# Half of each expert's down product in three products of fp16 halves

## The chip, the cores and the metric

One core of one Trainium2 chip runs the whole program. The metric is the device time of one execution in microseconds (us), taken as the median of several executions. Engines go by their names in the profile: PE (matrix products; PEld is its weight load), ACT (ScalarE), DVE (VectorE), POOL (GpSimd), SP (the queue that issues most loads).

## What is computed

The program is one layer of a small vision tower with 1152 tokens of 192 channels: a patch embedding, an attention without softmax over a scan, and a mixture of experts. Only the experts matter here. Each of 16 experts takes the 144 tokens that score highest for it, and

```
gate = silu(einsum('ecd,efd->ecf', xg, Wg))          # 192 -> 768
up   = einsum('ecd,efd->ecf', xg, Wu)                # 192 -> 768
out  = einsum('ecf,edf->ecd', gate * up, Wd)         # 768 -> 192, the down product
y    = zeros.at[topk_ids].add(out * topk_score)      # scattered back
```

All inputs and outputs are fp32. The result is `h + y + shared`.

## The kernel before

The last stage runs over the experts e = 0 to 15; every engine has its own instruction stream, written out by hand, and semaphores tie them. The hidden axis of 768 is six chunks m of 128; q = 0 is chunks 0 to 2 and q = 1 chunks 3 to 5.

The gate and up weights are already split: ACT writes the fp16 high half of 2048 times the weight (`high_part`, part "G" of 1536 columns and part "R" of 768), DVE the fp16 remainder (`low`), one expert ahead of its use. Each fp32 product there is three fp16 products (high*high, high*low, low*high). The down product is plain fp32: six chunks into 128 output rows (L1358) and six into the other 64, put by turns into the upper and lower half of the columns of PE (L1363).

PE's order for an expert is: `up(e,0)`, `down(e-1)`, `xg_in(e+1)` (turning gathered tokens), `up(e,1)`. Inside `up(e,1)`, between its gate and its up products, stand `rows(e-1)` (L1373, L1374), which turn the finished down product of the expert before and wait for `y_out(e-1)` of ACT (L628).

ACT's order is: `gates(e,0)` (silu, L632), `high(e+2)` (L601, parts G and R), `y_out(e-1)`, `xg_out(e+1)` (L623), `gates(e,1)`. DVE's order is: `hidden(e,0)` (gate times up, L1010), `low(e+1)` (L1003, G and R), `outputs(e-1)` (L997, times the score, into a ring of four buffers), `hidden(e,1)`.

POOL issues for each expert two scatters into the result (L449) and two gathers of a later expert (L439); a scatter waits until both scatters of the expert before have landed, since they add to the same rows. SP loads the weights of an expert into a ring of four slots, about three experts ahead.

Of the kernel before, what the change touches and what calls it, by code (L numbers as in the profile page):

```python
# [8 lines left out]
C = 192  # L9
# [9 lines left out]
E, TOPK = 16, 2  # L19
CAP = -(-T // E * TOPK)  # L20
HC = CAP // 2
F = 4 * C
FM = F // 128
# [10 lines left out]
GR = 2 * F + F  # L34
SLOTS = 4
SPLITS = 3
YO = 4
XSC = 256.0
WSC = 2048.0
ROUNDS = 15  # L40
NFULL = WIN // 128
SHORT = 3
# [6 lines left out]
def vit_tower_kernel(nc, xwin, wshift, kconst, proj_b, chan, wattn, gate_t, wshared, wexp_gu, wexp_d, wexp_last, out):  # L49
    fp32 = mybir.dt.float32  # L50
    f16 = mybir.dt.float16
# [3 lines left out]
    ALU = mybir.AluOpType  # L55
    ACT = mybir.ActivationFunctionType
# [4 lines left out]
    with ctx:  # L61
        def sb(name, shape, dt=fp32):
            return ctx.enter_context(nc.sbuf_tensor(name, shape, dt))

        def sem(name):
            return ctx.enter_context(nc.semaphore(name))
# [5 lines left out]
        R1 = sb("R1", [128, NJ * T + NJ * 5 * C])  # L72
# [33 lines left out]
        ring = sb("ring", [128, 4, WE])  # L106
# [24 lines left out]
        sg = R2[:, o_fs:o_fs + FM * CAP].rearrange("p (m t) -> p m t", m=FM)  # L131
        o_fs += FM * CAP
        yT = R2[:, o_fs:o_fs + 4 * CAP].rearrange("p (b t) -> p b t", b=2)
        assert o_fs + 4 * CAP <= 5 * SL
        hT = xn[:].rearrange("p i c -> p (i c)").rearrange("p (b m t) -> p b m t", b=2, m=FM)
# [33 lines left out]
        xg += [R2[0:HC, 2 * XR * k:2 * XR * (k + 1)].rearrange("p (h c) -> p h c", h=2) for k in range(E - 3)]  # L169
        assert 2 * XR * (E - 3) <= 2 * T + 2 * 384 + 3 * FSM * 384  # L170
        go = sb("go", [128, 1])
        xgT = R1[:, o[0]:o[0] + 4 * CAP].bitcast(f16).rearrange("p (b x k t) -> p b x k t", b=2, x=2, k=2)
        o[0] += 4 * CAP
        wsplit = R1[:, o[0]:o[0] + SPLITS * GR].bitcast(f16).rearrange("p (b x w) -> p b x w", b=SPLITS, x=2)
# [6 lines left out]
        flip = sb("flip", [128, 1], i32)  # L181
        trial = sb("trial", [128, ROUNDS + 1, 4], i32)
        cnt = sb("cnt", [128, 3], bf16)
# [10 lines left out]
        ps = ctx.enter_context(nc.psum_tensor("ps", [128, 8, 512], fp32))  # L194
# [16 lines left out]
        s_we = {x: [sem(f"s_we{x}{k}") for k in range(SLOTS)] for x in "GDR"}  # L211
# [72 lines left out]
        s_eu = sem("s_eu")  # L284
        s_sg = sem("s_sg")
        s_h = sem("s_h")
        s_yts = sem("s_yts")
        s_yt = sem("s_yt")
        s_ed = sem("s_ed")
# [15 lines left out]
        def tokcol(i):  # L305

            return i // 2, 256 * (i % 2)

        wexp = {"G": wexp_gu, "D": wexp_d, "R": wexp_last}
        ln_parts = ((0, 4), (4, NT))  # L310
# [73 lines left out]
        def _(pool):  # L384
# [18 lines left out]
            pool.wait_ge(s_const, 4)  # L403
            for b in range(ROUNDS):
                for c in range(1, 4):
                    last = g.memset(trial[:, b, c:c + 1], c << (2 * (ROUNDS - 1 - b)))
            last.then_inc(s_const, 1)
# [60 lines left out]
        def _(act):  # L468
            a = nc.scalar

            a.preload_act_table_set("natural_log_exp_and_others")
            n = 128 * NFULL
# [16 lines left out]
            for j in range(NJ):  # L489
# [5 lines left out]
                n = ROWS[j]  # L495
# [102 lines left out]
            def high_part(e, x):  # L598
                c0, c1 = parts[x]
                act.wait_ge(s_we[x][e % SLOTS], 16 * (e // SLOTS + 1))  # L600
                a.activation(wsplit[:, e % SPLITS, 0, c0:c1], ring[:, e % SLOTS, c0:c1], ACT.Copy,  # L601
                             scale=WSC).then_inc(s_hi, 1)

            def high(e):
                for x in "GR":
                    high_part(e, x)
# [14 lines left out]
            def xg_out(e):  # L621
                act.wait_ge(s_xgt, e + 1)
                a.copy(xgT[:, e % 2].rearrange("p x k t -> p k x t"),  # L623
                       ps[:, 4:6, 0:2 * CAP].rearrange("p k (x t) -> p k x t", x=2)).then_inc(s_xgs, 1)

            def y_out(e):
                act.wait_ge(s_ed, e + 1)
                a.copy(yT[:, e % 2, :], ps[:, 7, 0:2 * CAP]).then_inc(s_yts, 1)  # L628

            def gates(e, q):  # L630
                act.wait_ge(s_eu, 2 * e + q + 1)
                a.activation(sg[:, 3 * q:3 * q + 3, :], ps[:, q, 0:3 * CAP].rearrange("p (m t) -> p m t", m=3),  # L632
                             ACT.Silu, scale=1.0 / (XSC * WSC)).then_inc(s_sg, 1)

            xg_out(0)
            for e in range(E):
                gates(e, 0)
                if e + 2 < E:
                    high(e + 2)
                if e:  # L640
                    y_out(e - 1)
                if e + 1 < E:
                    xg_out(e + 1)
                gates(e, 1)
            y_out(E - 1)

        @block.vector
        def _(dve):
            v = nc.vector
# [139 lines left out]
            u = [0]  # L789
# [123 lines left out]
            def decide(b):  # L913
# [3 lines left out]
                                   accum_out=small[:, 7:8]))  # L917
                rs(v.tensor_scalar(flip[:], small[:, 7:8], float(1 << (2 * (ROUNDS - 1 - b))), None, ALU.mult))
                rs(v.scalar_tensor_tensor(cands[:, (b + 1) % 2, :], trial[:, b + 1, :], flip[:, 0:1],  # L919
# [7 lines left out]
            def rank_above():  # L927

                thr = cands[:, ROUNDS % 2, 0:1].bitcast(fp32)
                v.tensor_scalar(gt, sc, thr, None, ALU.is_gt, ALU.add, accum_out=cnt[:, 0:1])  # L930
                v.tensor_scalar(eq, sc, thr, None, ALU.is_equal, ALU.add, accum_out=cnt[:, 1:2]).then_inc(s_cnt, 1)
                dve.wait_ge(s_cnt, ROUNDS + 1)
                rs(v.tensor_tensor_scan(cum, zc, eq, 0.0, ALU.mult, ALU.add))
# [56 lines left out]
            def outputs(e):  # L990

                dve.wait_ge(s_yt, e + 1)
                if e >= YO:
                    dve.wait_ge(s_add[0], (e - YO + 1) * 16)
                    dve.wait_ge(s_add[1], (e - YO + 1) * 16)
                for hh in range(2):
                    v.tensor_scalar(yo[:, e % YO, hh, :], ps[0:HC, 6, 256 * hh:256 * hh + C],  # L997
                                    xg[e][:, hh, C + e:C + e + 1], None, ALU.mult).then_inc(s_yo, 1)

            def low(e, x):  # L1000
                c0, c1 = parts[x]
                dve.wait_ge(s_hi, 2 * e + 1 + (x == "R"))
                v.scalar_tensor_tensor(wsplit[:, e % SPLITS, 1, c0:c1], ring[:, e % SLOTS, c0:c1], WSC,  # L1003
                                       wsplit[:, e % SPLITS, 0, c0:c1], ALU.mult, ALU.subtract).then_inc(s_lo, 1)

            def hidden(e, q):
                dve.wait_ge(s_sg, 2 * e + q + 1)
                if e >= 2:
                    dve.wait_ge(s_ed, e - 1)
                v.scalar_tensor_tensor(hT[:, e % 2, 3 * q:3 * q + 3, :], ps[:, 2 + q, 0:3 * CAP].rearrange("p (m t) -> p m t", m=3),  # L1010
                                       1.0 / (XSC * WSC), sg[:, 3 * q:3 * q + 3, :], ALU.mult, ALU.mult).then_inc(s_h, 1)

            dve.wait_ge(s_go, 1)
            for x in "GR":
# [3 lines left out]
            for e in range(E):  # L1018
                hidden(e, 0)
                if 0 < e < E - 1:  # L1020
                    for x in "GR":
                        low(e + 1, x)
                if e:
                    outputs(e - 1)
                hidden(e, 1)
            outputs(E - 1)

        @block.tensor
        def _(pe):
            t = nc.tensor  # L1030
# [47 lines left out]
            for j in range(NJ):  # L1078
                n = ROWS[j]
# [11 lines left out]
                for i in range(NT):  # L1091
                    b, c = tokcol(i)
                    t.matmul(ps[:, b, c:c + C + 1], Xs[0:n, j, 128 * i:128 * i + 128], Wc[0:n, j, :],  # L1093
                             start=(j == 0 and c == 0), stop=(j == NJ - 1), skip_group_check=True)
                    if j == NJ - 1:
# [4 lines left out]
                        for k in range(*((i - 2, i - 1) if i < NT - 1 else (i - 2, NT)) if i >= 2 else (0, 0)):  # L1100
                            sb_, sc_ = sqcol(k)
                            last = t.matmul(ps[:, sb_, sc_:sc_ + 1], sqs[:, 128 * k:128 * k + 128], ones[:, 0:1],
                                            start=(k == 0), stop=True, skip_group_check=True)
# [44 lines left out]
            for p, n in enumerate(tuple(range(0, 12, 2)) + rorder[::2]):  # L1148
                m, q = n // 6, n % 6
# [4 lines left out]
                low, high = ps[:, n % 8, 0:288], ps[:, n % 8 + 1, 0:288]  # L1154
# [30 lines left out]
            for i in range(NT):  # L1185
                b, c = tokcol(i)
                pieces = ([(0, 128, 0, 128 * i)] if i < 4 else [(0, 64, 0, 512), (64, 128, 64, 0)] if i == 4
                          else [(0, 128, 64, 128 * i - HT)])
                for p0, p1, k0, c0 in pieces:
                    last = t.matmul(ps[p0:p1, b, c:c + C], yB[k0:k0 + 64, c0:c0 + p1 - p0], WA[k0:k0 + 64, 7, :],  # L1190
                                    start=(i >= whole and c == 0), stop=(i < whole), skip_group_check=True)
# [14 lines left out]
            for i in range(NT):  # L1206
                pe.wait_ge(s_xn[1], i + 1)
                c = 128 * (i % 4)
# [5 lines left out]
            for w, (k1, done) in enumerate(((128, s_xt[1]), (64, s_xt2))):  # L1214
                for s in (0, 2, 4, 6, 1, 3, 5, 7):
# [3 lines left out]
                                    start=(w == 0 and s % 2 == 0), stop=(w == 1 and s % 2 == 1), skip_group_check=True)  # L1219
# [72 lines left out]
            for g_ in range(16):  # L1292
# [9 lines left out]
                     stop=True).then_inc(s_rp, 1)  # L1302
# [44 lines left out]

            def down(e):
                W = ring[:, e % SLOTS, :]
                pe.wait_ge(s_we["D"][e % SLOTS], 16 * (e // SLOTS + 1))  # L1350
                pe.wait_ge(s_h, 2 * e + 1)
                if e:
                    pe.wait_ge(s_yts, e)
                for m in range(FM):
                    if m == FM // 2:
                        pe.wait_ge(s_h, 2 * e + 2)
                    c = GR + C * m
                    t.matmul(ps[:, 7, 0:CAP], W[:, c:c + 128], hT[:, e % 2, m, :], start=(m == 0), stop=(m == FM - 1),  # L1358
                             skip_group_check=True)
                for m in range(FM):  # L1360
                    c = GR + C * m + 128
                    p = 64 * (m % 2)
                    last = t.matmul(ps[p:p + 64, 7, CAP:2 * CAP], W[:, c:c + 64], hT[:, e % 2, m, :], start=False,  # L1363
                                    stop=(m >= FM - 2), skip_group_check=True)
                last.then_inc(s_ed, 1)
# [92 lines left out]
```

## Time and profile before

| what | value |
|---|---|
| median of three executions | 296.87 us (292.54 to 296.97) |
| the profiled execution | 291.98 us, of it 290.0 us span |
| granted PE clock, mean | 0.979 |
| PE busy | 257.6 us, 89% of the span |
| PEld busy | 194.8 us, 67% |
| DVE busy | 196.9 us, 68% |
| ACT busy | 116.9 us, 40% |
| POOL busy | 110.2 us, 38% |
| moved by DMA | 44.11 MB |

The span runs from the first to the last instruction; 1.98 us of the execution's time lie outside it. Busy shares are means over stages with different limits. Times below are us from the span's start unless marked ns.

### The profile page before, as it was taken

How to read it: one execution, taken by the hardware profiler on the slowest of the kernel's cores; microseconds unless marked ns; L12 is line 12 of the kernel's file. 1: busy time of each engine (PE TensorE's matmuls, PEld its weight loads, DVE VectorE, ACT ScalarE, POOL GpSimd, SP SyncE). 2: the span in 40 equal slices, each digit the busy share in tenths (PEclk: the TensorE clock that was granted, in tenths of full speed). 3: DMA queues.
4: the chain of work that ended last, by engine and by line, in shares of the span. 5: the costliest groups of instructions: out<-in, count | busy, mean ns of one | idle time of the engine just before them, and what ended most of it. 6: DMA issues, size and time to landing. Idle time of an engine off the chain costs nothing.

```text
span 290.0 us, 6463 instructions
## 1 busy us (share of the span) xinstructions
PE 257.6 (89%) x2665; PEld 194.8 (67%) x2665; DVE 196.9 (68%) x487; ACT 116.9 (40%) x195; POOL 110.2 (38%) x148
## 2 busy tenths in 40 slices
PE   8999989999998869996886999999999999999800
PEld 5878974655556533334775888888888888888700
DVE  5779949879899987899847366666666666665110
ACT  2455510236860153441104655555555555532100
POOL 8000334000000300000028776777776758555550
PEclk9999999999999999999999999999999999999965
DMA  7999000000000969400112899898899886411120
GB/s 231 316 385 413 20 0 0 2 1 0 2 0 1 341 256 334 181 0 2 41 44 73 290 328 283 263 290 260 260 289 280 273 272 165 105 18 15 18 22 8
DMA packets 18726, 44.11 MB, mean 152 GB/s; under 512 B 5001, under 2 KB 9994, under 8 KB 18698
## 3 DMA queue, kind: packets, MB, share of 16 engines
q1 hardware_dynamic: 13208, 39.97, 39.7%
q0 software_dynamic: 5120, 3.70, 8.3%
q8 instruction: 21, 0.34, 0.5%
q10 hardware_dynamic: 370, 0.03, 0.1%
q14 instruction: 7, 0.06, 0.1%
HBM read 40.07 MB, written 3.61 MB: 151 GB/s over the span
## 4 chain that ended last, share of the span: by engine, by line
DVE 25%; DMA 24%; PE 18%; POOL 16%; issue 9%; ACT 4%; SPq 1%; POOLq 0%; DVEq 0%
DMA out_h<-R,idx 19%; POOL out_h L449 11%; PE ps L1093 6%; DVE R L909 4%; DMA R<-in_wshift 4%; POOL R L439 3%; PE ps L1144 3%; DVE bst L740 2%; PE ps L1048 2%; DVE R L925 1%; DVE R L801 1%; DMA R<-xrows,idx 1%; DVE cands L919 1%; PE ps L1337 1%; DVE h L759 1%
## 5 line engine op out<-in xcount | busy, mean ns | idle before, releaser
L449 POOL DMA_INDIRECT out_h<-R,idx x32 | 53.5, 1671 | 30.2 <-DMA out_h<-R,idx 20.4
L439 POOL DMA_INDIRECT R<-xrows,idx x32 | 39.0, 1219 | 59.1 <-DVE idx L988 49.8
L1010 DVE SCALAR_TENSOR_TENSOR xn<-ps,R 128x432 f32<-128x432 f32 x32 | 19.4, 607 | 39.3 <-ACT R L632 39.3
L1337 PE MATMUL ps<-R 128*128 128x144 f16 x576 | 44.0, 225 | 0.0
L1003 DVE SCALAR_TENSOR_TENSOR R<-ring,R 128x1536 f16<-128x1536 f32 (+1 forms) x32 | 41.9, 1353 | 3.0 <-POOL go L453 3.0
L1337 PEld LDWEIGHTS ps<-R 128*128 128x128 f16 x576 | 36.2, 97 | 2.7 <-issue 0.2
L632 ACT ACTIVATE R<-ps 128x432 f32<-128x432 f32 x32 | 17.0, 530 | 50.0 <-PE ps L1344 50.0
L601 ACT ACTIVATE R<-ring 128x1536 f16<-128x1536 f32 (+1 forms) x32 | 35.5, 1155 | 0.0
L1358 PE MATMUL ps<-xn,ring 128*128 128x144 f32 x192 | 28.1, 295 | 0.3 <-DVE xn L1010 0.3
L1093 PE MATMUL ps<-XW,R 128*128 128x193 f32 (+1 forms) x144 | 26.4, 334 | 0.0
L1144 PE MATMUL ps<-R 64*128 64x280 f32 (+7 forms) x128 | 26.0, 413 | 0.4 <-ACT R L529 0.4
L1358 PEld LDWEIGHTS ps<-xn,ring 128*128 128x128 f32 x192 | 24.4, 190 | 2.4 <-DVE xn L1010 0.6
L1093 PEld LDWEIGHTS ps<-XW,R 128*128 128x128 f32 (+1 forms) x144 | 23.2, 190 | 1.7 <-issue 1.4
L1344 PE MATMUL ps<-R 64*128 64x144 f16 x576 | 23.6, 223 | 0.0
L1144 PEld LDWEIGHTS ps<-R 64*128 64x128 f32 (+3 forms) x128 | 15.4, 161 | 10.8 <-issue 5.9
L1038 PE MATMUL ps<-ones 128*128 128x256 bf16 x125 | 19.1, 295 | 3.3 <-POOL ones L387 1.1
L1344 PEld LDWEIGHTS ps<-R 64*128 64x128 f16 x576 | 17.6, 93 | 3.7
L422 POOL TENSOR_SCALAR st<-bag 128x4 f32<-128x4 f32 (+1 forms) x4 | 0.9, 230 | 50.5 <-DVE bag L745 50.5
L997 DVE TENSOR_SCALAR R<-ps,R 72x192 f32<-72x192 f32 x32 | 11.8, 410 | 12.0 <-PE ps L1374 9.5
L1038 PEld LDWEIGHTS ps<-ones 128*128 128x128 bf16 x125 | 10.3, 104 | 11.1 <-DVE h L759 2.2
L668 DVE SCALAR_TENSOR_TENSOR XW<-R,KCN,XW 128x192 f32<-128x192 f32 (+1 forms) x32 | 13.3, 417 | 4.2 <-ACT XW L486 3.4
L1363 PE MATMUL ps<-xn,ring 128*64 128x144 f32 x192 | 15.3, 295 | 0.0
(207 smaller groups left out, 411.1 us busy)
## 6 DMA issues: line engine op xcount, KB each, us to landing
ring<-in_wexp_gu SPq DMA_DIRECT2D x16, 768.0 KB, 4.7
ring<-in_wexp_d SPq DMA_DIRECT2D x16, 576.0 KB, 7.4
ring<-in_wexp_last SPq DMA_DIRECT2D x16, 384.0 KB, 5.8
R<-in_xwin SPq DMA_DIRECT2D x7, 576.0 KB, 13.3
R<-in_wshift SPq DMA_DIRECT2D x7, 480.0 KB, 12.5
WS<-in_wshared SPq DMA_DIRECT2D x1, 864.0 KB, 16.5
xrows<-xn SPq DMA_DIRECT2D x1, 864.0 KB
out_h<-h SPq DMA_DIRECT2D x3, 288.0 KB, 2.2
```

The costliest lines, as they stand in the source:

```text
L439: g.indirect_dma_start(xg[e][:, hh, :], None, xrows, bass.IndirectOffsetOnAxis(idx[:, 2 * e + hh:2 * e + hh + 1], 0)).then_inc(s_xg[e], 16)
L449: g.indirect_dma_start(out, bass.IndirectOffsetOnAxis(idx[:, 2 * e + hh:2 * e + hh + 1], 0), yo[:, e % YO, hh, :], None, compute_op=ALU.ad ...
L601: a.activation(wsplit[:, e % SPLITS, 0, c0:c1], ring[:, e % SLOTS, c0:c1], ACT.Copy, scale=WSC).then_inc(s_hi, 1)
L632: a.activation(sg[:, 3 * q:3 * q + 3, :], ps[:, q, 0:3 * CAP].rearrange("p (m t) -> p m t", m=3), ACT.Silu, scale=1.0 / (XSC * WSC)).then_ ...
L1003: v.scalar_tensor_tensor(wsplit[:, e % SPLITS, 1, c0:c1], ring[:, e % SLOTS, c0:c1], WSC, wsplit[:, e % SPLITS, 0, c0:c1], ALU.mult, ALU.s ...
L1010: v.scalar_tensor_tensor(hT[:, e % 2, 3 * q:3 * q + 3, :], ps[:, 2 + q, 0:3 * CAP].rearrange("p (m t) -> p m t", m=3), 1.0 / (XSC * WSC), ...
L1038: t.matmul(ps[:, bank, 0:256], fill[:, 0:128], fill, start=True, stop=True)
L1093: t.matmul(ps[:, b, c:c + C + 1], Xs[0:n, j, 128 * i:128 * i + 128], Wc[0:n, j, :], start=(j == 0 and c == 0), stop=(j == NJ - 1), skip_gr ...
L1144: last = t.matmul(o_, w_, x, start=(begin and y == 0), stop=(end and y == len(ts) - 1), skip_group_check=True)
L1337: t.matmul(ps[:, 2 * u + q, CAP * m:CAP * m + CAP], W[:, wx, c:c + 128], x[:, xx, 0, :], start=(m == 0 and y == 0), stop=False, skip_group ...
L1344: last = t.matmul(ps[:, 2 * u + q, CAP * m:CAP * m + CAP], W[p:p + 64, wx, c:c + 128], x[p:p + 64, xx, 1, :], start=False, stop=(y == 2), ...
L1358: t.matmul(ps[:, 7, 0:CAP], W[:, c:c + 128], hT[:, e % 2, m, :], start=(m == 0), stop=(m == FM - 1), skip_group_check=True)
```

## The change

The first three chunks of each expert's down weights are split by ACT (`down_high`, 576 columns, into `dsplit`) and DVE (`down_low`, in place in the ring). The hidden values of these chunks are made in fp32 in the gate's buffer, and split by ACT (`hidden_high`) and DVE (`hidden_low`) into the place where the fp32 values stood. PE takes nine fp16 products for three fp32 products, for the 128 rows and for the 64. Chunks 3 to 5 stay fp32. ACT's order becomes gates, G, `hidden_high`, R, `y_out`, `xg_out`, `down_high`, gates; DVE's becomes hidden, G, `hidden_low`, R, `outputs`, `down_low`, hidden.

```diff
+        dsplit = R1[:, 0:DH].bitcast(f16).rearrange("p (b w) -> p b w", b=2)
...
+        def hidden16(e, x):
+            n = FM // 2 * CAP
+            both = hT[:, e % 2, 0:FM // 2, :].rearrange("p m t -> p (m t)").bitcast(f16)
+            return both[:, n * x:n * x + n].rearrange("p (m t) -> p m t", m=FM // 2)
...
             def y_out(e):
                 act.wait_ge(s_ed, e + 1)
-                a.copy(yT[:, e % 2, :], ps[:, 7, 0:2 * CAP]).then_inc(s_yts, 1)
+                a.activation(yT[:, e % 2, :], ps[:, 7, 0:2 * CAP], ACT.Copy, scale=1.0 / (HSC * WSC)).then_inc(s_yts, 1)
+
+            def hidden_high(e):
+                act.wait_ge(s_hf, e + 1)
+                a.copy(hidden16(e, 0), sg[:, 0:FM // 2, :]).then_inc(s_hh, 1)
+
+            def down_high(e):
+                act.wait_ge(s_we["D"][e % SLOTS], 16 * (e // SLOTS + 1))
+                if e >= 2:
+                    act.wait_ge(s_ed, e - 1)
+                a.activation(dsplit[:, e % 2, :], ring[:, e % SLOTS, GR:GR + DH], ACT.Copy, scale=WSC).then_inc(s_dh, 1)
...
             for e in range(E):
                 gates(e, 0)
                 if e + 2 < E:
-                    high(e + 2)
+                    high_part(e + 2, "G")
+                hidden_high(e)
+                if e + 2 < E:
+                    high_part(e + 2, "R")
                 if e:
                     y_out(e - 1)
                 if e + 1 < E:
                     xg_out(e + 1)
+                down_high(e)
                 gates(e, 1)
...
+                if q == 0:
+                    v.scalar_tensor_tensor(gate, u, HSC / (XSC * WSC), gate, ALU.mult, ALU.mult).then_inc(s_hf, 1)
+                else:
+                    v.scalar_tensor_tensor(hT[:, e % 2, 3:6, :], u, HSC / XSC, gate, ALU.mult, ALU.mult).then_inc(s_h, 1)
+
+            def hidden_low(e):
+                dve.wait_ge(s_hh, e + 1)
+                v.tensor_tensor(hidden16(e, 1), sg[:, 0:FM // 2, :], hidden16(e, 0), ALU.subtract).then_inc(s_h, 1)
+
+            def down_low(e):
+                dve.wait_ge(s_dh, e + 1)
+                w = ring[:, e % SLOTS, GR:GR + DH]
+                v.scalar_tensor_tensor(ring[:, e % SLOTS, GR:GR + DH // 2].bitcast(f16), w, WSC, dsplit[:, e % 2, :],
+                                       ALU.mult, ALU.subtract).then_inc(s_dl, 1)
...
                 hidden(e, 0)
                 if 0 < e < E - 1:
-                    for x in "GR":
-                        low(e + 1, x)
+                    low(e + 1, "G")
+                hidden_low(e)
+                if 0 < e < E - 1:
+                    low(e + 1, "R")
                 if e:
                     outputs(e - 1)
+                down_low(e)
                 hidden(e, 1)
...
             def down(e):
-                pe.wait_ge(s_we["D"][e % SLOTS], 16 * (e // SLOTS + 1))
+                pe.wait_ge(s_dl, e + 1)
                 pe.wait_ge(s_h, 2 * e + 1)
...
+                terms = [(m, w, hidden16(e, x)) for m in range(FM // 2)
+                         for w, x in ((dsplit[:, e % 2, :], 0), (dsplit[:, e % 2, :], 1), (low16, 0))]
+                for n, (m, w, x) in enumerate(terms):
+                    t.matmul(ps[:, 7, 0:CAP], w[:, C * m:C * m + 128], x[:, m, :], start=(n == 0), stop=False,
+                             skip_group_check=True)
+                pe.wait_ge(s_h, 2 * e + 2)
+                for m in range(FM // 2, FM):
...
+                for n, (m, w, x) in enumerate(terms):
+                    p = 64 * (n % 2)
+                    t.matmul(ps[p:p + 64, 7, CAP:2 * CAP], w[:, C * m + 128:C * m + C], x[:, m, :], start=False, stop=False,
+                             skip_group_check=True)
```

## Rows read from the trace of the kernel before

**Rows 1.** The page's chain that ended last, shares of the span by engine.

```profile
DVE 25%; DMA 24%; PE 18%; POOL 16%; issue 9%; ACT 4%; SPq 1%; POOLq 0%; DVEq 0%
```

**Rows 2.** Busy time by stretch: PE, PEld, DVE, ACT, POOL; clock, DMA share, GB/s.

```profile
230.00:240.00 10.00, 10.00 (x150) 8.66 (x148) 6.83 (x9) 6.83 (x10) 6.56 (x5) 1.00 0.90 297
250.00:260.00 10.00, 10.00 (x157) 8.85 (x155) 5.54 (x8) 4.98 (x8) 4.67 (x3) 1.00 0.23 26
```

**Rows 3.** Timeline of PE over one expert: start, us, instructions, idle before them.

```profile
191.28 1.30 PE L1337 MATMUL ps<-R 128*128 128x144 f16 x18
192.52 0.74 PE L1344 MATMUL ps<-R 64*128 64x144 f16 x18
193.18 1.74 PE L1358 MATMUL ps<-xn,ring 128*128 128x144 f32 x12
194.85 0.96 PE L1363 MATMUL ps<-xn,ring 128*64 128x144 f32 x12
195.74 0.18 PEld L1312 LDWEIGHTS ps<-id,R 72*128 72x128 f16 x4 [0.20 <-issue]
...
196.74 0.11 PEld L1373 LDWEIGHTS ps<-ident,R 128*72 128x72 f32 x1
```

**Rows 4.** Timeline of ACT, then of DVE, over the same expert.

```profile
193.29 0.53 ACT L632 ACTIVATE R<-ps 128x432 f32<-128x432 f32 x1 [1.37 <-PE ps L1344]
193.72 2.21 ACT L601 ACTIVATE R<-ring 128x1536 f16<-128x1536 f32 x2
195.85 0.40 ACT L628 COPY R<-ps 128x288 f32<-128x288 f32 x1
196.34 0.64 ACT L623 CAST R<-ps 128x576 f16<-128x576 f32 x1
198.69 0.53 ACT L632 ACTIVATE R<-ps 128x432 f32<-128x432 f32 x1 [1.72 <-PE ps L1344]
200.59 0.53 ACT L632 ACTIVATE R<-ps 128x432 f32<-128x432 f32 x1 [1.37 <-PE ps L1344]
...
193.86 0.61 DVE L1010 SCALAR_TENSOR_TENSOR xn<-ps,R 128x432 f32<-128x432 f32 x1 [1.29 <-ACT R L632]
194.38 2.62 DVE L1003 SCALAR_TENSOR_TENSOR R<-ring,R 128x1536 f16<-128x1536 f32 x2
197.46 0.74 DVE L997 TENSOR_SCALAR R<-ps,R 72x192 f32<-72x192 f32 x2 [0.46 <-PE ps L1374]
```

**Rows 5.** Groups of the expert stage by form: busy us, mean ns, idle before.

```profile
L1003 DVE SCALAR_TENSOR_TENSOR R<-ring,R 128x1536 f16<-128x1536 f32 x14 | 24.5, 1753 | 0.0
L601 ACT ACTIVATE R<-ring 128x1536 f16<-128x1536 f32 x13 | 19.2, 1476 | 0.0
L1003 DVE SCALAR_TENSOR_TENSOR R<-ring,R 128x768 f16<-128x768 f32 x14 | 13.3, 954 | 0.0
L601 ACT ACTIVATE R<-ring 128x768 f16<-128x768 f32 x14 | 11.7, 834 | 0.0
```

**Rows 6.** Timeline of the last expert: its y_out, rows and outputs.

```profile
274.39 0.40 ACT L628 COPY R<-ps 128x288 f32<-128x288 f32 x1 [2.63 <-PE ps L1363]
274.84 0.11 PEld L1373 LDWEIGHTS ps<-ident,R 128*72 128x72 f32 x1 [0.77 <-ACT R L628]
...
275.54 0.74 DVE L997 TENSOR_SCALAR R<-ps,R 72x192 f32<-72x192 f32 x2 [3.14 <-PE ps L1374]
```

**Rows 7.** Timeline of POOL's scatters, and DVE's last low beside one.

```profile
199.12 1.51 POOL L449 DMA_INDIRECT out_h<-R,idx  x1 [0.83 <-DMA out_h<-R,idx]
...
260.25 2.92 POOL L449 DMA_INDIRECT out_h<-R,idx  x1 [2.62 <-DMA out_h<-R,idx]
261.75 0.95 DVE L1003 SCALAR_TENSOR_TENSOR R<-ring,R 128x768 f16<-128x768 f32 x1
...
267.53 1.47 POOL L449 DMA_INDIRECT out_h<-R,idx  x1 [2.60 <-DMA out_h<-R,idx]
...
279.22 1.47 POOL L449 DMA_INDIRECT out_h<-R,idx  x1 [2.58 <-DMA out_h<-R,idx]
```

More of the change, by code:

```diff
@@ L39 @@
 WSC = 2048.0
+HSC = 16.0
+DH = FM // 2 * C
 ROUNDS = 15
@@ L286, in vit_tower_kernel @@
         s_h = sem("s_h")
+        s_hf = sem("s_hf")
+        s_hh = sem("s_hh")
+        s_dh = sem("s_dh")
+        s_dl = sem("s_dl")
         s_yts = sem("s_yts")
@@ L1009, in hidden @@
                     dve.wait_ge(s_ed, e - 1)
-                v.scalar_tensor_tensor(hT[:, e % 2, 3 * q:3 * q + 3, :], ps[:, 2 + q, 0:3 * CAP].rearrange("p (m t) -> p m t", m=3),
-                                       1.0 / (XSC * WSC), sg[:, 3 * q:3 * q + 3, :], ALU.mult, ALU.mult).then_inc(s_h, 1)
+                gate = sg[:, 3 * q:3 * q + 3, :]
+                u = ps[:, 2 + q, 0:3 * CAP].rearrange("p (m t) -> p m t", m=3)
+                if q == 0:
[10 more added lines that the diff above has]
+                                       ALU.mult, ALU.subtract).then_inc(s_dl, 1)
             dve.wait_ge(s_go, 1)
@@ L1353, in down @@
                     pe.wait_ge(s_yts, e)
-                for m in range(FM):
-                    if m == FM // 2:
-                        pe.wait_ge(s_h, 2 * e + 2)
+                low16 = W[:, GR:GR + DH // 2].bitcast(f16)
+                terms = [(m, w, hidden16(e, x)) for m in range(FM // 2)
[5 more added lines that the diff above has]
+                for m in range(FM // 2, FM):
                     c = GR + C * m
-                    t.matmul(ps[:, 7, 0:CAP], W[:, c:c + 128], hT[:, e % 2, m, :], start=(m == 0), stop=(m == FM - 1),
+                    t.matmul(ps[:, 7, 0:CAP], W[:, c:c + 128], hT[:, e % 2, m, :], start=False, stop=(m == FM - 1),
                              skip_group_check=True)
-                for m in range(FM):
+                for n, (m, w, x) in enumerate(terms):
+                    p = 64 * (n % 2)
+                    t.matmul(ps[p:p + 64, 7, CAP:2 * CAP], w[:, C * m + 128:C * m + C], x[:, m, :], start=False, stop=False,
+                             skip_group_check=True)
+                for m in range(FM // 2, FM):
                     c = GR + C * m + 128
```

## The prediction

> **What bounds the kernel now.** I read the chain that ended last first. No engine holds more than a quarter of it [rows 1], and in its last third it walks from scatter to scatter of POOL, not along PE. Then the table of stretches: PE is busy through the whole of both expert stretches at clock 1.00, ACT and DVE between 50% and 68% [rows 2]. So two chains run side by side in the expert stage, and both have to be priced.
>
> The first is PE's loop. The q = 0 silu of one expert starts at 193.29 and that of the next at 200.59 [rows 4]: a period of 7.30 us, without a hole in PE that an engine's result would explain. The second is POOL's chain: scatter, landing, next scatter. For expert 4, DVE's outputs start at 197.46 [rows 4] and the scatter 1.66 us later at 199.12 [rows 7]; outputs of expert 12 start eight periods of 7.30 later, at 255.86, and its scatter at 260.25, 4.39 later; the last outputs start at 275.54 [rows 6] and the last expert's scatter at 279.22 [rows 7], 3.68 later. POOL has fallen behind PE, so PE's last 2 us are not on the path: were the lag 1.66 again, the end would come 3.68 - 1.66 = 2.0 us earlier.
>
> **What the change takes from PE.** Eighteen fp16 products of 144 columns take 192.52 - 191.28 = 1.24 us, 0.069 each. The six fp32 products for 128 rows take 194.85 - 193.18 = 1.67, 0.278 each, four times as much. Eighteen fp16 products on half the array take 193.18 - 192.52 = 0.66, or 0.073 for two side by side; the six fp32 products for 64 rows take 195.74 - 194.85 = 0.89, 0.297 for two side by side [rows 3]. After the change the 128 rows cost 9 x 0.069 + 3 x 0.278 = 1.45 in place of 1.67. The 64 rows cost 4.5 pairs x 0.073 + 1.5 x 0.297 = 0.77 in place of 0.89. `down` falls from 2.56 to 2.23: **0.33 us for each expert**. If the nine fp16 products for 64 rows did not run in pairs, they would cost 0.62 in place of 0.33 and the saving would be 0.04. I take 0.33, since the fp32 products of the same shape do run in pairs.
>
> **What it adds to ACT, ahead of a wait of PE.** Two widths of the split on ACT (1536: 1476 ns, 768: 834 ns) give 0.836 ns a column and 192 ns fixed [rows 5]. `hidden_high`, 432 columns, is then 0.55 us, and `down_high`, 576 columns, 0.67. In this stream an instruction starts about 0.09 before the one ahead of it ends (193.29 + 0.53 is 193.82, and the next starts at 193.72; 193.72 + 2.21 is 195.93, and y_out starts at 195.85 [rows 4]). The waits that ACT now meets are met early: `hidden(e,0)` ends at 194.47 [rows 4], and G would end at 195.20. But `hidden_high` stands ahead of `y_out(e-1)`, and `rows(e-1)` on PE waits for that.
>
> I count from the q = 0 silu's start (193.29 here). Before, y_out starts at 2.56 and ends at 2.96; the answer reaches PE's weight load about 0.05 later (274.39 + 0.40 = 274.79, load at 274.84 [rows 6]), so 3.01. PE comes to its rows at 196.74 [rows 3], which is 3.45. There were 0.44 us to spare. After, y_out starts at 2.56 + 0.55 - 0.09 = 3.02, ends at 3.42, and its answer is there at 3.47. PE, 0.33 faster, comes at 3.12 and **waits 0.35 us**. It leaves at 3.47 in place of 3.45, and the rest of the period, 7.30 - 3.45 = 3.85, is unchanged. The period becomes 7.32. The gain on PE is given back inside the same expert, because the slack of 0.44 and the saving of 0.33 together are just what 0.46 of ACT and a wait cost. Thirteen iterations (e = 1 to 13) have both a split ahead and a y_out: 13 x 0.02 = +0.3 us. In e = 14 and 15 there is no split ahead, so the 0.33 stand there twice, but behind the scatters they are worth nothing at the end.
>
> The bounds: `hidden_high` at no less than 0.53 (the silu of that width, [rows 4]) and no more than 0.64 (the fp16 cast of 576 columns, [rows 4]); the overlap at three joints from 0.09 to nothing. That puts the period between 7.30 and 7.30 + 0.02 + 0.09 + 0.27 = 7.68.
>
> **What else ACT and DVE get.** After y_out, ACT has xg_out (0.64) and `down_high`, done at 3.42 + 0.55 + 0.58 = 4.55; the next silu is due at 198.69 [rows 4], 5.40. Covered by 0.85 us; without that cover it would delay the q = 1 silu one for one. DVE by the same two-width line (1753 and 954 ns: 1.04 ns a column, 155 fixed [rows 5]) takes 0.60 for `hidden_low` and 0.75 for `down_low`. Its order then ends G at 2.84, `hidden_low` at 3.36, R at 4.22 (before 3.71, from 194.38 + 2.62), outputs about 4.93, `down_low` 5.63, and `hidden(e,1)` is due at 5.97, after the silu. PE needs `hidden_low` and R for `up(e+1,0)` at 5.30 and `down_low` at 7.2: both are early. The load queue of SP, which waits for R, starts its loads half a microsecond later, and they are for three experts on. y_out as a scaled copy I price like its plain one.
>
> **What it does to POOL.** The scatter at 260.25 takes 2.92 us; the one at 267.53, with no low beside it, 1.47. DVE's last low of that expert ends at 261.75 + 0.95 = 262.70 and the long scatter 0.47 later [rows 7]. So a scatter that starts inside the lows is held until they end. From there two steps give 279.22 - 267.53 = 11.69, 5.85 each, and the end follows. With `hidden_low` between G and R the lows end 0.52 later (4.22 against 3.70), and a scatter that is held is let go **0.5 us later**. It can be held once on the path to the end, at the last low, since before that the lag is renewed each period; I take +0.5, with nothing to +0.5 as bounds.
>
> The Trainium skill speaks against the change here: "SBUF — State Buffer", section "Who interferes with whom", says that a DVE instruction with two SBUF inputs and a GpSimd instruction that reads SBUF block one another, the later one wholly. Both new DVE instructions have two SBUF inputs, and by that rule the second, `down_low`, may hold a scatter too. The trace agrees for the lows (2.92 against 1.47); for an instruction like `hidden_low` no run here shows it. With the rule +0.5, without it for `hidden_low` nothing.
>
> **The sum.** +0.3 from the period and +0.5 from the held scatter is +0.8 us on the profiled 291.98, so 292.8. The profiled execution stands 4.9 under the median of 296.87, so I carry the difference over: **297.7 us**.
>
> **The rivals.** *ACT is late by more* (the slower side). The place is `rows(e-1)`; the price is 13 times what y_out's answer is later than 3.45; it decides from the point where `hidden_high` with its joints costs more than 0.44. With 0.64 and no overlap the period is 7.68: 13 x 0.38 = 4.9, and 0.5 from the held scatter, makes 302.3. For it: no row shows ACT taking up a value of DVE in the middle of this stream, nor PE starting again after a hole here. Against: `high_part`, y_out and xg_out wait on semaphores as well, and where these are met early the overlap stands. *The scatters catch up.* With period 7.32 the lag may stay at 1.66 through the stage. PE's last outputs then start at 275.54 + 0.3 - 0.66 = 275.2, the scatter at 276.8, 2.4 earlier than before: 294.5. For it: at expert 4 the lag is small, with DMA at 90% [rows 2], and only a low that catches a scatter made it large. Against: nothing in the change pulls the scatters out of the lows, and DVE's new work makes the catch wider. *PE keeps its 0.33.* If y_out were not late, 15 x 0.33 = 4.9 us would come off PE's loop, and with the scatters at a lag of 1.66 another 2.0: 290.0. Against: no ACT row of that width is under 0.53, and y_out can't go ahead of it. By the rule of the skill `down_low` is a fourth: it holds a scatter that starts between 4.87 and 5.63. Scatters start 1.66 or more after outputs, which start at 4.19, so at 5.85: just missed. If it caught each of them by half its length, 0.37 x 13 = 4.9, it would be 301.8; the trace gives it little. *It doesn't do what it says*: fp16 products for 64 rows without pairs leave `down` at 2.52, PE arrives at 3.41, and y_out still decides: 297.7 again.
>
> **How the numbers follow.** Forecast, with the products in pairs or not, 0.52. Scatters catch up, 0.20. ACT late by more, or `down_low` in the way, 0.21. PE keeps its gain, 0.07. The executions of the kernel before lie 4.5 apart, so about 2% (5.9 us) is what a measurement of it can tell from no change. Over 302.8 lies most of the tail of the late ACT, 0.13; under 290.9 the kept gain, 0.07; the rest, 0.80, is within. The range leaves out half of the two outer cases: from 291.5 to 301.5. Both bounds also cover the lower of the times shown, 292.54.
>
> **What would show it.** In the profile after: `down` of some 2.2 us in place of 2.56; a hole in PE of about 0.35 ahead of the first L1373-like transpose, released by y_out, in each expert from 1 to 13, and none in 14 and 15; a period of 7.3; `hidden_high` near 0.55 on ACT between the two splits; R's low ending half a microsecond later. Wrong would be: no hole there (then the period falls to 7.0), a hole over 0.5, a hole at `down` for `down_low` or at `up` for the lows, or a scatter lag under 2 us in the last experts.

## The result, and the profile after

The changed kernel takes 294.72 us (median of 20 executions, 293.19 to 301.47), the kernel before, beside it, 293.62 us (20 executions, 289.83 to 306.59). The ratio is 1.0074, 95% interval 1.0045 to 1.0103: some 2 us slower, within 2%. A ratio leaves out the executions that are over 1.5% above the shortest of their kernel, a median does not, so the two need not agree.

The profiled execution has a span of 293.6 us, 3.6 more than before. It splits at three points that both traces have: the first silu of the experts, the last outputs on DVE, the last expert's first scatter.

| stretch | before | after | difference |
|---|---|---|---|
| to the first silu of expert 0 | 157.80 | 159.63 | +1.83 |
| from there to the last outputs | 117.74 | 116.98 | -0.76 |
| from there to the last expert's scatter | 3.68 | 6.19 | +2.51 |
| from there to the end | 10.8 | 10.8 | 0.0 |

The first silu, before and after:

```profile
157.80 0.53 ACT L632 ACTIVATE R<-ps 128x432 f32<-128x432 f32 x1 [2.14 <-PE ps L1344]
```

```profile
159.63 0.53 ACT L655 ACTIVATE R<-ps 128x432 f32<-128x432 f32 x1 [2.14 <-PE ps L1388]
```

In these two executions PE's loop became shorter, and POOL's lag behind it ate more than that. The first 1.83 us lie ahead of the experts, in the routing stage, which the change does not touch. The table of stretches there, of the kernel before:

```profile
140.00:150.00 10.00, 8.71 (x59) 7.08 (x58) 7.26 (x18) 1.27 (x4) 0.00 (x0) 1.00 0.17 59
```

and of the changed kernel (the third number from the right is the granted clock of PE):

```profile
140.00:150.00 10.00, 9.91 (x54) 8.61 (x55) 6.92 (x17) 1.28 (x4) 0.00 (x0) 0.83 0.18 61
```

PE was granted 0.83 on the mean of these ten us (part of them at the lower level of 1.2 GHz), in the kernel before 1.00 (2.4 GHz). The stretch from 105 to 115 shows the same pair of clocks, 1.00 and 0.83. The dips are not the change's own: e3a and e3b below, which have the kernel before's PE code there, were granted 0.83 from 140 to 150 as well and reach the first silu at 159.59 and 159.64; n_after, which has the changed kernel's, was granted 1.00 and reaches it at 157.93. Whether they come more often with the changed program, the runs don't say.

One expert of the changed kernel, timeline, to lay beside [rows 3, 4]. ACT and PE first:

```profile
195.11 0.53 ACT L655 ACTIVATE R<-ps 128x432 f32<-128x432 f32 x1 [1.37 <-PE ps L1388]
195.54 1.48 ACT L614 ACTIVATE R<-ring 128x1536 f16<-128x1536 f32 x1
196.91 0.54 ACT L645 CAST xn<-R 128x432 f16<-128x432 f32 x1
197.31 0.18 PEld L1356 LDWEIGHTS ps<-id,R 72*128 72x128 f16 x4 [0.20 <-issue]
197.35 0.84 ACT L614 ACTIVATE R<-ring 128x768 f16<-128x768 f32 x1
198.10 0.40 ACT L641 ACTIVATE R<-ps 128x288 f32<-128x288 f32 x1
198.55 0.11 PEld L1426 LDWEIGHTS ps<-ident,R 128*72 128x72 f32 x1 [0.20 <-ACT R L641]
...
202.27 0.30 PE L1402 MATMUL ps<-xn,R 128*128 128x144 f16 x2
202.38 0.53 ACT L655 ACTIVATE R<-ps 128x432 f32<-128x432 f32 x1 [1.37 <-PE ps L1388]
...
204.58 0.18 PEld L1356 LDWEIGHTS ps<-id,R 72*128 72x128 f16 x4 [0.20 <-issue]
```

Read it from silu to silu: 202.38 - 195.11 = 7.27 us in place of 7.30. `hidden_high` (L645) is 0.54; y_out (L641) starts 2.99 after the silu and PE's transposes 3.44 after it, with a hole of 0.20 that y_out ends. `down` runs from 202.27 to 204.58, 2.31 in place of 2.56.

The end of the same trace, DVE and POOL, to lay beside [rows 6, 7]:

```profile
257.43 0.73 DVE L1024 TENSOR_SCALAR R<-ps,R 72x192 f32<-72x192 f32 x2
257.77 1.46 POOL L462 DMA_INDIRECT out_h<-R,idx  x1 [0.30 <-issue]
258.08 0.74 DVE L1051 SCALAR_TENSOR_TENSOR ring<-ring,R 128x576 f16<-128x576 f32 x1
...
261.65 1.75 DVE L1030 SCALAR_TENSOR_TENSOR R<-ring,R 128x1536 f16<-128x1536 f32 x1
261.80 2.94 POOL L462 DMA_INDIRECT out_h<-R,idx  x1 [2.57 <-DMA out_h<-R,idx]
...
265.04 2.39 POOL L462 DMA_INDIRECT out_h<-R,idx  x1 [0.30 <-issue]
265.35 0.74 DVE L1051 SCALAR_TENSOR_TENSOR ring<-ring,R 128x576 f16<-128x576 f32 x1
...
269.96 1.47 POOL L462 DMA_INDIRECT out_h<-R,idx  x1 [2.53 <-DMA out_h<-R,idx]
...
271.73 2.10 POOL L462 DMA_INDIRECT out_h<-R,idx  x1 [0.30 <-DVE R L1024]
271.75 0.74 DVE L1051 SCALAR_TENSOR_TENSOR ring<-ring,R 128x576 f16<-128x576 f32 x1
...
276.61 0.74 DVE L1024 TENSOR_SCALAR R<-ps,R 72x192 f32<-72x192 f32 x2 [3.11 <-PE ps L1427]
277.02 1.47 POOL L462 DMA_INDIRECT out_h<-R,idx  x1 [3.19 <-issue]
282.80 1.47 POOL L462 DMA_INDIRECT out_h<-R,idx  x1 [2.56 <-issue]
```

Three scatters are long (2.94, 2.39, 2.10 in place of 1.47), and each ends 1.34 us after the DVE instruction beside it: 263.40 and 264.74, 266.09 and 267.43, 272.49 and 273.83. The first is held by low G, as before; the other two by `down_low`, which is new. It does not hold every scatter that comes near: the one at 257.77 starts 0.31 ahead of `down_low`, as the one at 265.04 does, and takes 1.46.

Over the whole stage fourteen scatters are held, in place of five before, and twelve of them by low G. Yet the lag (from an expert's outputs to its first scatter) at expert 12 is the same in both kernels: 261.80 - 257.43 = 4.37 here, 4.39 before. The 2.51 arise behind it. Two holds by `down_low` make 0.93 + 0.64 = 1.57 of it, longer waits ahead of the first scatters of the last three experts 0.45, and the last outputs, which come 19.18 after those of expert 12 in place of 19.68, the remaining 0.50.

A lag is that of one execution, though. With the PE loop of the kernel before, whose lag is 3.68, the profiles of c2, e3a and e3b below end on lags of 1.45, 1.71 and 11.40. So the table alone does not show the cause; the experiments have to.

### The profile page after: what moved, and what is told of

Read it like the earlier page. It is cut to its first block and busy times, and to the rows that moved or that the text cites. A ratio compares the mean times of both kernels' runs of the same rounds, so it can differ in the third digit from the quotient of the medians.

```text
span 293.6 us, 6733 instructions
## 1 busy us (share of the span) xinstructions
PE 259.1 (88%) x2761; PEld 193.0 (66%) x2761; DVE 215.0 (73%) x519; ACT 132.1 (45%) x227; POOL 114.6 (39%) x148
## 5 line engine op out<-in xcount | busy, mean ns | idle before, releaser
L462 POOL DMA_INDIRECT out_h<-R,idx x32 | 60.8, 1901 | 27.3 <-issue 17.8
L452 POOL DMA_INDIRECT R<-xrows,idx x32 | 36.3, 1135 | 61.1 <-DVE idx L1015 51.8
L1030 DVE SCALAR_TENSOR_TENSOR R<-ring,R 128x1536 f16<-128x1536 f32 (+1 forms) x32 | 43.0, 1351 | 3.0 <-POOL go L466 3.0
L614 ACT ACTIVATE R<-ring 128x1536 f16<-128x1536 f32 (+1 forms) x32 | 37.1, 1160 | 0.0
L1040 DVE SCALAR_TENSOR_TENSOR R<-ps,R 128x432 f32<-128x432 f32 x16 | 9.7, 608 | 19.6 <-ACT R L655 19.6
L1188 PEld LDWEIGHTS ps<-R 64*128 64x128 f32 (+3 forms) x128 | 15.4, 161 | 10.8 <-issue 5.9
L1407 PE MATMUL ps<-xn,ring 128*128 128x144 f32 x96 | 15.2, 295 | 0.3 <-DVE xn L1042 0.3
L936 DVE TENSOR_SCALAR_CACHE_REDUCE R<-R,cands 128x144 f32<-128x144 f32 x45 | 13.9, 359 | 0.5
L1042 DVE SCALAR_TENSOR_TENSOR xn<-ps,R 128x432 f32<-128x432 f32 x16 | 9.7, 608 | 5.8 <-ACT R L655 5.7
```

Of the source, the lines that this page charges most:

```text
L452: g.indirect_dma_start(xg[e][:, hh, :], None, xrows, bass.IndirectOffsetOnAxis(idx[:, 2 * e + hh:2 * e + hh + 1], 0)).then_inc(s_xg[e], 16)
L462: g.indirect_dma_start(out, bass.IndirectOffsetOnAxis(idx[:, 2 * e + hh:2 * e + hh + 1], 0), yo[:, e % YO, hh, :], None, compute_op=ALU.ad ...
L936: last = v.tensor_scalar(to, sc, cands[:, b % 2, c + 1:c + 2].bitcast(fp32), None, ALU.is_ge, ALU.add, accum_out=cnt[:, c:c + 1])
L1188: last = t.matmul(o_, w_, x, start=(begin and y == 0), stop=(end and y == len(ts) - 1), skip_group_check=True)
```

## The experiments

Two theories stood against one another. **S**: PE's gain is mostly given back at y_out, and the end is set by POOL's scatters, which DVE's new instructions hold. **P**: the end is set by PE's loop alone. Twelve kernels were run; a ratio is always to the kernel before, run beside them. In the diffs "-" is the kernel it starts from.

**e1_yout_first**, from the changed kernel:

```diff
-                    high_part(e + 2, "G")
-                hidden_high(e)
-                if e + 2 < E:
-                    high_part(e + 2, "R")
+                    high(e + 2)
                 if e:
                     y_out(e - 1)
+                hidden_high(e)
```

On DVE, in the same way, `hidden_low` goes behind both lows.

> The changed kernel with only the order of ACT and DVE altered: y_out goes ahead of hidden_high, and hidden_low behind both lows. Theory S (PE's gain is given back at y_out, and the end is set by POOL's scatters, which DVE's new instructions hold): the 0.20 us hole of PE ahead of its transposes closes, the period falls from 7.27 to about 7.0, so PE's loop ends 3 to 4 us earlier than in the changed kernel, but the last scatter moves by no more than 1.5 us; ratio to the kernel before 1.001 to 1.008. Theory P (the end is set by PE's loop alone): the whole 3 to 4 us come off, ratio 0.994 to 0.997.

Measured: 299.68 us beside 295.49, ratio 1.0124 (1.0043 to 1.0204): slower than the kernel before. From the changed kernel it can't be told apart, whose interval, 1.0045 to 1.0103, lies inside this one. The hole is gone and the period 7.07, yet the end is late in the profile. Timeline of POOL, ACT, DVE and SP:

```profile
182.48 0.33 SPq L362 DMA_DIRECT2D ring<-in_wexp_gu  x1
...
183.26 1.47 POOL L462 DMA_INDIRECT out_h<-R,idx  x1 [0.30 <-issue]
...
185.81 0.53 ACT L655 ACTIVATE R<-ps 128x432 f32<-128x432 f32 x1 [1.37 <-PE ps L1385]
...
191.14 1.59 POOL L462 DMA_INDIRECT out_h<-R,idx  x1 [3.81 <-issue]
...
192.88 0.53 ACT L655 ACTIVATE R<-ps 128x432 f32<-128x432 f32 x1 [1.38 <-PE ps L1385]
...
273.42 0.74 DVE L1022 TENSOR_SCALAR R<-ps,R 72x192 f32<-72x192 f32 x2 [3.11 <-PE ps L1424]
...
288.14 1.47 POOL L462 DMA_INDIRECT out_h<-R,idx  x1 [2.57 <-issue]
```

The last outputs start at 273.42, the last expert's scatter 14.7 us later. Behind a scatter that starts at 183.26, just after SP's weights at 182.48, the next one starts only at 191.14: POOL idles 3.81. P is refuted. S expected the last scatter to move by no more than 1.5 us, and missed that: in this execution it comes 5.3 later than in the changed kernel's. POOL's chain was slower here, not only no faster; e3b below shows that a faster PE is not needed for that.

**e2_psum_operand**, from the changed kernel; the same for `hidden_low`:

```diff
-                v.scalar_tensor_tensor(ring[...].bitcast(f16), w, WSC, dsplit[:, e % 2, :],
-                                       ALU.mult, ALU.subtract).then_inc(s_dl, 1)
+                v.scalar_tensor_tensor(ring[...].bitcast(f16)..., w..., 0.0,
+                                       ps[:, 6, 0:CAP].unsqueeze(1).to_broadcast([128, 4, CAP]),
+                                       ALU.mult, ALU.mult).then_inc(s_dl, 1)
```

> The changed kernel, with hidden_low and down_low of the same sizes reading their second input from PSUM in place of SBUF, so that they compute zeros: the low halves of the down product are left out of the result. Theory S: these two no longer hold a scatter (none is extended to 1.3 us after the end of a down_low), the period stays 7.27, and the end comes 1 to 2.5 us earlier than in the changed kernel: ratio to the kernel before 0.999 to 1.004. Theory P: nothing changes against the changed kernel, ratio 1.005 to 1.010.

Measured: 293.14 us beside 295.49, ratio 0.9974 (0.9931 to 1.0017). The last outputs start at 276.64, as in the changed kernel (276.61), and the last expert's scatter 1.84 earlier. Its timeline, where the changed kernel has 265.04 and 2.39:

```profile
265.08 1.46 POOL L462 DMA_INDIRECT out_h<-R,idx  x1 [0.30 <-issue]
...
265.38 0.74 DVE L1052 SCALAR_TENSOR_TENSOR ring<-ring,ps 128x576 f16<-128x576 f32 x1
...
280.96 1.47 POOL L462 DMA_INDIRECT out_h<-R,idx  x1 [2.54 <-DMA out_h<-R,idx]
```

The same scatter meets the same instruction of 0.74 us, 0.30 behind its start in both; with the second input in PSUM it takes 1.46, in SBUF 2.39. One row is not proof, since the one at 257.77 took 1.46 beside an SBUF input too; but no scatter of this trace is held by either of the two instructions, and the interval of the ratio lies wholly below the changed kernel's. The Trainium skill says that a DVE instruction with two SBUF inputs contends with a GpSimd instruction that reads SBUF ("SBUF — State Buffer", "Who interferes with whom"). Here the trace agrees for `down_low`. That the later of the two is the one blocked, as the prediction has it from there, is not what the row at 265.04 shows: the scatter starts 0.31 ahead and is the one that takes longer.

**e3a_extra_two_sbuf** and **e3b_extra_one_sbuf**, from the kernel before (b reads the last operand from `ps[:, 6, 0:CAP]`):

```diff
+            def extra(e):
+                dve.wait_ge(s_we["D"][e % SLOTS], 16 * (e // SLOTS + 1))
+                v.scalar_tensor_tensor(spare[:, 1, :]..., ring[:, e % SLOTS, GR:GR + DH]..., 0.0, spare[:, 0, :]..., ALU.mult, ALU.mult)
...
                     outputs(e - 1)
+                extra(e)
                 hidden(e, 1)
```

> The kernel before with one extra instruction on DVE for each expert, at the place of down_low (behind outputs), 576 columns with both inputs in SBUF, whose result nobody uses. PE and ACT are as before. Theory S: scatters are held at its end, the lag of the last scatter behind the last outputs grows from 3.7 to 5 or 6 us, period stays 7.30: 1 to 2.5 us, ratio 1.003 to 1.009. Theory P: DVE is not the bound, ratio 1.000 within 0.003.

> As the run with the extra instruction of two SBUF inputs, but the second input is read from PSUM. Theory S: no scatter is held by it, ratio 1.000 within 0.003. If it is DVE's time as such that costs (hidden or outputs coming later): the same ratio as with two SBUF inputs.

Measured, beside 295.49: a 296.81 us (290.40 to 303.88), ratio 0.9956 (0.9855 to 1.0057); b 293.65 us (289.86 to 304.27), ratio 0.9975 (0.9929 to 1.0021). S expected a to be slower, and that is not shown: the interval holds 1. a's trace is of an execution of 291.62. There the last outputs start at 277.40 and the scatter at 279.11, a lag of 1.7, and no scatter of it is held by the extra instruction. What such an instruction costs in time, the pair does not say.

b's trace, of an execution of 301.36, says two other things:

```profile
187.43 1.51 POOL L451 DMA_INDIRECT out_h<-R,idx  x1 [0.99 <-issue]
...
199.44 1.51 POOL L451 DMA_INDIRECT out_h<-R,idx  x1 [4.79 <-issue]
...
229.19 0.74 DVE L1019 SCALAR_TENSOR_TENSOR R<-ring,ps 128x576 f16<-128x576 f32 x1
229.77 1.48 POOL L451 DMA_INDIRECT out_h<-R,idx  x1 [0.30 <-issue]
...
277.41 0.74 DVE L999 TENSOR_SCALAR R<-ps,R 72x192 f32<-72x192 f32 x2 [3.13 <-PE ps L1387]
...
288.81 1.47 POOL L451 DMA_INDIRECT out_h<-R,idx  x1 [2.56 <-issue]
```

A scatter that starts inside the extra instruction, at 229.77, is not held (1.48), nor are two more at 251.57 and 258.87 (1.51 each): its second input is in PSUM. And with PE's period at 7.30 the step from scatter to scatter reaches 199.44 - 187.43 = 12.01, and the last lag is 11.40. Neither a faster PE nor a new instruction with two SBUF inputs is needed for a long lag.

**n_before, n_after, n_e1**, from the kernel before, the changed one and e1, in each:

```diff
             for e in range(E):
-                scatter(e)
+                if e == E - 1:
+                    scatter(e)
```

with the waits on the scatters left out taken away too (`outputs` no longer waits for its buffer; a gather waits for `outputs`).

> The kernel before with all scatters but the last expert's left out (and the waits on them), so that only the last expert's rows are added to the result: PE's loop without POOL's chain behind it. Theory S: the period stays 7.30, and the end follows the last outputs by 1.5 to 2 us of POOL and one landing, so 3 to 6 us come off against the kernel before. Theory P: the end was PE's anyway, under 2.5 us come off.

> The changed kernel with the same scatters left out. Both theories: the period is 7.27 and PE's last outputs come 0.5 to 1 us earlier than in the kernel before with its scatters left out, since the hole at the transposes gives back most of what the products save. Theory S: the two kernels without scatters end within 1.2 us of one another, the changed one first, in place of 2.2 us later with scatters.

> The changed kernel with y_out ahead of hidden_high, and the same scatters left out. Theory S: PE's loop keeps what the products save, the period is 7.05 to 7.07 in every expert, and it ends 2.5 to 3.5 us before the changed kernel without scatters, although with scatters it ended some 4 us after it. If instead the new order itself cost time on PE, it would end no earlier.

Measured, beside 296.45: 288.48, 286.21 and 284.30 us; ratios 0.972 (0.9628 to 0.9812), 0.9675 (0.9588 to 0.9762) and 0.961 (0.9527 to 0.9693), four executions each. With POOL's chain out of the way the order of the medians is the reverse of the one with it: PE's loop is what each edit says it is. From the q = 1 silu of expert 0 to the last outputs, the loop takes 113.35, 112.46 and 109.82 us. These are the rows for the kernel before, the changed one and e1, all without scatters:

```profile
164.39 0.53 ACT L630 ACTIVATE R<-ps 128x432 f32<-128x432 f32 x1 [2.73 <-PE ps L1339]
...
277.74 0.74 DVE L992 TENSOR_SCALAR R<-ps,R 72x192 f32<-72x192 f32 x2 [3.13 <-PE ps L1369]
```

```profile
162.34 0.53 ACT L653 ACTIVATE R<-ps 128x432 f32<-128x432 f32 x1 [0.22 <-PE ps L1383]
...
274.80 0.74 DVE L1019 TENSOR_SCALAR R<-ps,R 72x192 f32<-72x192 f32 x2 [3.11 <-PE ps L1422]
```

```profile
162.75 0.53 ACT L653 ACTIVATE R<-ps 128x432 f32<-128x432 f32 x1
...
272.57 0.74 DVE L1017 TENSOR_SCALAR R<-ps,R 72x192 f32<-72x192 f32 x2 [3.11 <-PE ps L1419]
```

The medians do not fit S in size: n_before is 8.0 below the kernel before (3 to 6 expected), n_after 2.3 below n_before (1.2 at most), n_e1 1.9 below n_after (2.5 to 3.5). There are four executions of each, and the ratios' intervals overlap. By the traces the change is worth 0.89 us of this stretch, and y_out's place another 2.64.

**l_e1**, from e1:

```diff
             for e in range(SLOTS, E):
...
-                weights(e, "G")
-                weights(e, "R")
```

and ACT no longer waits for them.

> The changed kernel with y_out ahead of hidden_high, all scatters in, but the gate and up weights of experts 4 to 15 are not loaded (those of experts 0 to 3 are used again, so the result is wrong for them); the down weights are loaded. Two thirds of the traffic of this stage are gone. If a scatter is late because it lands behind a burst of weights, it lands 3 to 4 us after its second part starts in place of 5 to 8, POOL's step falls to 7.1 or below, the lag of the last scatter to 2 to 5 us in place of 14.7, and the time is 5 to 10 us below the same order with all loads. If DVE's holds alone make the lag, at most 2 us come off.

Measured: 287.25 us, ratio 0.968 (0.9595 to 0.9766), against e1's 1.0124. POOL's and DVE's timeline:

```profile
185.78 1.51 POOL L460 DMA_INDIRECT out_h<-R,idx  x1 [0.37 <-issue]
187.60 1.48 POOL L460 DMA_INDIRECT out_h<-R,idx  x1 [0.30 <-issue]
...
192.85 1.51 POOL L460 DMA_INDIRECT out_h<-R,idx  x1 [0.37 <-issue]
...
274.12 0.74 DVE L1020 TENSOR_SCALAR R<-ps,R 72x192 f32<-72x192 f32 x2 [3.11 <-PE ps L1422]
...
275.94 1.47 POOL L460 DMA_INDIRECT out_h<-R,idx  x1 [2.58 <-DMA out_h<-R,idx]
```

POOL's step is 192.85 - 185.78 = 7.07, PE's period, no scatter is held from end to end (the longest takes 1.54), and the last lag is 1.8. Without most of the weights, the scatters keep up with the faster PE and are never held by a low.

**c1_loads_early** (from e1) and **c2_before_loads_early** (from the kernel before), SP's loop over the experts:

```diff
-                sp.wait_ge(s_lo, 2 * (e - SLOTS) + 2)
-                weights(e, "G")
-                weights(e, "R")
                 if e >= SLOTS + 2:
                     sp.wait_ge(s_ed, e - SLOTS - 1)
                     weights(e - 2, "D")
+                sp.wait_ge(s_lo, 2 * (e - SLOTS) + 1)
...
+                weights(e, "G")
+                sp.wait_ge(s_lo, 2 * (e - SLOTS) + 2)
+                weights(e, "R")
```

> The changed kernel with y_out ahead of hidden_high, and SP's burst of weights for one expert taken apart: the down weights first, at the end of a down product, then G and R each when its own low is done, so that most of the burst is issued 1 to 2 us earlier in each expert and nothing is left out. Theory S with the burst as the cause of late landings: scatters land within 5 us more often, POOL's step falls from 7.8 to 7.3 or less, the last scatter's lag from 14.7 to under 8, and the ratio to the kernel before from 1.012 to 0.980 to 1.000. If only the amount of traffic counts and not when it is issued: 1.005 to 1.020 as with the late burst.

> The kernel before with the same order of loads and nothing else. Theory S: its scatters land earlier too, so some of its lag of 3.7 goes, and fewer executions are long: ratio 0.985 to 0.998. If only the amount of traffic counts: 1.000 within 0.004.

Measured: c1 296.76 us beside 292.59, ratio 1.0106 (1.0008 to 1.0204), a miss: the time of issue alone does not do it. In its trace a scatter that starts in low G is held and the step after it is long:

```profile
177.22 1.51 POOL L463 DMA_INDIRECT out_h<-R,idx  x1 [1.39 <-DMA out_h<-R,idx]
178.91 2.62 DVE L1029 SCALAR_TENSOR_TENSOR R<-ring,R 128x1536 f16<-128x1536 f32 x2
179.03 2.97 POOL L463 DMA_INDIRECT out_h<-R,idx  x1 [0.30 <-issue]
...
188.25 1.73 POOL L463 DMA_INDIRECT out_h<-R,idx  x1 [3.66 <-issue]
```

That is 11.03 us from scatter to scatter. c2 took 291.35 us, ratio 0.9984 (0.9946 to 1.0022): no difference that can be told; that is a hair outside what S expected and inside what the amount of traffic alone would give. Its twelve executions lie between 289.32 and 293.28, the eighteen of the kernel before beside it between 289.20 and 299.90, seven of them over 294. That fits the forecast of fewer long executions, and twelve are too few to settle it.

**c5_early_and_cut** and **c6_cut_only**, from c1 and from e1:

```diff
-                v.scalar_tensor_tensor(wsplit[:, e % SPLITS, 1, c0:c1], ring[:, e % SLOTS, c0:c1], WSC, ...).then_inc(s_lo, 1)
+                step = 512 if x == "G" else 384
+                for a0 in range(c0, c1, step):
+                    a1 = a0 + step
+                    last = v.scalar_tensor_tensor(wsplit[:, e % SPLITS, 1, a0:a1], ring[:, e % SLOTS, a0:a1], WSC, ...)
+                last.then_inc(s_lo, 1)
```

> The changed kernel with y_out ahead of hidden_high and the loads issued early, and with DVE's lows cut into pieces (G in three of 512 columns, R in two of 384), nothing left out. If a scatter is held only until the DVE instruction in flight ends, a hold costs 0.6 us at most in place of 1.75, no scatter falls behind the next burst, POOL's step is PE's period of 7.1 and the lag at the end 1.5 to 4 us: ratio to the kernel before 0.980 to 0.992. If a hold lasts as long as DVE has such instructions back to back, cutting them changes nothing: ratio 1.00 to 1.02.

> The changed kernel with y_out ahead of hidden_high and DVE's lows cut in the same pieces, with the loads as they were. If the hold is what makes a scatter miss its place ahead of the next burst: the ratio falls from 1.012 to 0.985 to 1.000. If the late burst alone does it, whatever DVE holds: it stays at 1.005 to 1.020.

Measured: c5 296.26 us, ratio 0.9965 (0.9889 to 1.0042); c6 294.22 us, ratio 1.0046 (0.9992 to 1.0101), beside 292.15. Both miss their range; cutting the lows brings e1's order from 1.0124 to 1.0046, with intervals that overlap, so a gain is not shown. c5's executions run from 287.99 to 297.73. None of these versions is shown to beat the kernel before.

## Why the prediction was right

The range, the sign (a little slower) and the class (within 2%) held, and so did PE's half of the mechanism, each of its terms within 0.15 us. POOL's half was mis-sized, for a reason that the prediction had looked at and put aside.

In part this was luck. The 297.7 carried over the median of three executions, 296.87; twenty give 293.62, and the forecast stands 3.0 above the 294.72 measured. A range of ten us holds the kernel before as well. And of the two terms of +0.8, the period's came out with the other sign and the scatters' five times as large; together they make some +2.

- *The saving on PE*: 0.33 predicted for each expert, 0.25 found (2.31 in place of 2.56). The 0.20 of idle PEld at the end of `down` [rows 3] stands in full after the change too; I had shared it out over the products and halved it.
- *y_out late*: the answer at 3.47 after the silu predicted, transposes at 3.44 found; `hidden_high` 0.55 predicted, 0.54 found. The hole was 0.20, not 0.35, for the most part since PE saved less. The period is 7.27, not 7.32. Thirteen times the difference from 7.30 is -0.4 us in place of +0.3. Where no split stands ahead, in the last step from silu to silu, it falls to 7.07, as the account of the hole wants it.
- *The other queues of ACT and DVE*: `down_high` 0.70 (0.67 predicted), `hidden_low` 0.60 (0.60), `down_low` 0.74 (0.75), none of them on PE's path before the last expert.
- *The held scatter*: this term was +0.5 and is the one that failed. The lag grew by 2.5 us in the traces, 1.57 of it by holds. Two parts of its working are wrong. The hold does not last until the lows are over, it ends with the instruction in flight: the scatter at 261.80 ends 1.34 after low G, although `hidden_low` and R follow at once, and the 2.92 of [rows 7] is the same sum (low G ran until 1.34 before its end). So `hidden_low` between G and R cost nothing there. And `down_low`, dismissed because an expert's first scatter starts after it, can catch the second one when the lag is over 4: 0.9 and 0.6 us at the end, though not at 257.77, with a lag of 4.4 as well. Experiment e2 shows this part: with one operand of each new DVE instruction moved the last scatter starts 1.84 earlier, and the ratio goes from 1.0074 to 0.9974 (against different runs of the kernel before).
- *The rivals*: "PE keeps its 0.33" was given up for want of an order that allows it. e1 is that order, and PE's stretch fell by 2.64 us with the scatters out of the way, but with them in it the time did not fall. The rival's premise that scatters follow at a small lag is what failed. "The scatters catch up" is what l_e1 does without two thirds of the loads. The fourth, `down_low` in the way of a scatter, was given little weight and was the part that bore on the result, for the second scatter of an expert and not the first.

What stays open: why 9 to 12 us sometimes pass from an expert's first scatter to the next expert's. l_e1 shows that the loads are needed for it, c1 that issuing them earlier does not cure it, e3b that it comes with the kernel before's PE loop as well. That a hold brings it on is argued from c1's rows and not shown, since c5 has a step of 9.4 us with no scatter held beyond 1.53 ahead of it. And since the last lag differs this much between executions of one loop, how much of the 2.5 us of lag would stand in a mean over many traces is not known; e2's ratio is the better measure of `down_low`'s part.

## What to carry to other kernels

An engine that is busy all the time is not the bound if what follows it is already late: read the lag of the last consumer (here outputs to scatter) at several places before pricing a gain, and price what the gain does to that consumer. Moving work to idle engines is free only as long as no one waits behind it in their order, and no third engine is held by what they run: keep one operand of a DVE instruction in PSUM where POOL issues indirect transfers beside it, or place it where none starts. To see what an edit of the loop itself is worth, run it with the chain behind it left out.

## What the runs showed of the hardware

An indirect scatter that meets a DVE instruction with both inputs in SBUF ends 1.33 to 1.38 us after that instruction, whatever follows on DVE at once (all nineteen held scatters of the two main profiles, by low G and `down_low`); alone it takes 1.47. Beside an instruction with one input in PSUM it is not held (e3b, 1.48 from a start inside one). A scatter that starts 0.31 ahead of `down_low` is held at 265.04 and not at 257.77, and one that starts 0.16 ahead of low G is not (194.22 in the kernel before, 1.48 us); the runs do not say why. With the same PE loop, executions of the kernel before spread over some 10 us and more beside each set of runs. POOL's step from an expert's scatter to the next was 7.07 with a third of the loads (l_e1), up to the last two experts within 0.1, and with all of them reached 12 (e3b).
